# Batch 0's first norm as a scale spread by TensorE over x loaded channels first, with centring and modulation folded into the encoders

## The edit

x of batch 0 is passed a second time as `x_turned`, transposed on the host (channels first, 128 x 2048), and loaded by ScalarE's queue in four pieces of 256 KB into XT0. Statistics are still taken from X. For units 0 to 3 VectorE's `normed1`, TensorE's `turned` and ScalarE's `modulated` are gone. Instead TensorE's `rstd_rows(w)` multiplies rstd, broadcast along the free axis as the stationary operand, by the identity, which spreads the scale of each token over all partitions in PSUM, and VectorE's `scaled(w)` writes HT = that * XT0. Centring and modulation go into the weights: enc_q0 = centre @ (enc_q * (1 + ca)), with `q_shift` = enc_q^T sa as the bias of `queries`; likewise enc_v0 and `v_shift`, which `values` adds as a product with a row of ones for steps 0 to 7. ScalarE scales and copies these (`encoders`, `value_encoders`), TensorE multiplies them. `centre` moves next to `ident` in the constants.

TensorE begins with ten products of 128 x 512 bf16 on a zeroed tile `idle`, and has three more between rstd_rows(0) and the encoders. Loads: SP's queue issues x0 in two halves, x1 to x3, the second parts of the tables, x4 to x7, the third parts; ScalarE's issues the first parts and the four pieces of XT0. ScalarE's load of the gelu table goes from behind `queries(0)` to behind `queries(1)`. GpSimd's `normed1` of batch 1 no longer waits for `turned` of the unit four before.

```diff
-            for w in range(B * UNITS):
-                sp.dma_start(X[:, w * UT:(w + 1) * UT, :].rearrange("p k d -> p (k d)"),
-                             x[:, w * UT * D:(w + 1) * UT * D]).then_inc(x_loaded[w], 16)
+            load(0, UT // 2, x_begun)
+            load(UT // 2, UT // 2, x_loaded[0])
+            for w in range(1, UNITS):
+                load(w * UT, UT, x_loaded[w])
+            tables(1)
+            for w in range(UNITS, B * UNITS):
+                load(w * UT, UT, x_loaded[w])
+            tables(2)
...
             g = nc.gpsimd
+            g.memset(idle[:], 0.0).then_inc(idle_ready, 1)
             g.memset(W[:], 0.0).then_inc(cleared, 1)
...
-            for k in range(3):
-                act.dma_start(WE[:, w_cuts[k]:w_cuts[k + 1]], weights[:, w_cuts[k]:w_cuts[k + 1]]).then_inc(weights_loaded[k], 16)
-                act.dma_start(CO[:, c_cuts[k]:c_cuts[k + 1]], consts[:, c_cuts[k]:c_cuts[k + 1]]).then_inc(consts_loaded[k], 16)
+            act.dma_start(WE[:, 0:w_cuts[1]], weights[:, 0:w_cuts[1]]).then_inc(weights_loaded[0], 16)
+            act.dma_start(CO[:, 0:c_cuts[1]], consts[:, 0:c_cuts[1]]).then_inc(consts_loaded[0], 16)
+            for w in range(UNITS):
+                act.dma_start(XT0[:, w], x_turned[:, w * UNIT:(w + 1) * UNIT]).then_inc(xt_loaded[w], 16)
...
+            def encoders():
+
+                act.wait_ge(mod_ready, 1)
+                a.activation(enc_scaled[:, 0], we("enc_q"), ACT.Copy, scale=mod[:, 1, 0:1]).then_inc(enc_scaled_ready, 1)
+
+            def encoders_copied():
+
+                act.wait_ge(enc_product, 1)
+                a.activation(q_shift[:], pE1, ACT.Copy)
+                a.activation(enc_q0[:], pE, ACT.Copy).then_inc(enc_ready, 1)
...
-            act.wait_ge(mod_ready, 1)
-            modulated(0)
+            encoders()
             rstd_units(2, 1)
-            modulated(1)
+            encoders_copied()
             rstd_units(3, 1)
             queries(0)
+            queries(1)
             a.preload_act_table_set(GELU)
-            modulated(2)
-            queries(1)
-            modulated(3)
             queries(2)
             queries(3)
...
+            value_encoders()
             scores(0, 0)
             rstd_units(6, 2)
+            value_encoders_copied()
             act.wait_ge(gate_product, 1)
...
+            def scaled(w):
+
+                dve.wait_ge(xt_loaded[w], 16)
+                dve.wait_ge(spread, w + 1)
+                v.tensor_tensor(unit(HT, w).rearrange("p s (g q) -> p g s q", q=SQ),
+                                pT1[w].rearrange("p (g s q) -> p g s q", s=NS, q=SQ),
+                                XT0[:, w].rearrange("p (g s q) -> p g s q", s=NS, q=SQ), ALU.mult).then_inc(h_ready, 1)
...
             moments1(1)
-            normed1(0)
             dve.wait_ge(mod_product, 1)
             modulation(0)
             moments1(2)
-            normed1(1)
+            scaled(0)
             moments1(3)
-            normed1(2)
-            normed1(3)
+            scaled(1)
+            scaled(2)
+            scaled(3)
...
+            def kept_busy(count):
+
+                for _ in range(count):
+                    t.matmul(bank[4][:, :], idle[:, 0:P], idle[:], start=True, stop=True)
+
+            def rstd_rows(w):
+
+                pe.wait_ge(rstd1_ready, w + 1)
+                need(pe, h_ready, w - 1)
+                for c in range(UT):
+                    k = w * UT + c
+                    last = t.matmul(pT1[w][:, c * P:(c + 1) * P], rstd1[:, k:k + 1].to_broadcast([P, P]), ident,
+                                    start=True, stop=True)
+                last.then_inc(spread, 1)
+
+            def encoders():
+
+                pe.wait_ge(mod_ready, 1)
+                t.matmul(pE1, we("enc_q"), mod[:, 0, 0:1], start=True, stop=True)
+                pe.wait_ge(enc_scaled_ready, 1)
+                t.matmul(pE, co("centre"), enc_scaled[:, 0], start=True, stop=True).then_inc(enc_product, 1)
+
+            def value_encoders():
+
+                pe.wait_ge(enc_scaled_ready, 2)
+                t.matmul(pEV, co("centre"), enc_scaled[:, 1], start=True, stop=True)
+                t.matmul(pEV1, mod[:, 0, 0:1], we("enc_v"), start=True, stop=True).then_inc(enc_product, 1)
...
+            pe.wait_ge(idle_ready, 1)
+            kept_busy(10)
             modulation(0)
             pe.wait_ge(consts_loaded[0], 16)
-            turned(0)
-            turned(1)
+            rstd_rows(0)
+            kept_busy(3)
+            encoders()
+            rstd_rows(1)
             query_product(0)
-            turned(2)
+            rstd_rows(2)
             query_product(1)
-            turned(3)
+            rstd_rows(3)
             query_product(2)
             modulation(1)
             query_product(3)
...
             scores(1)
+            value_encoders()
             spectrum()
...
                     need(pe, v_copied, i)
+                    shifted = i < SB
+                    if shifted:
+                        pe.wait_ge(enc_ready, 2)
+                        t.matmul(pV.rearrange("p (s d) -> p s d", s=NS), co("row0")[0:1, :],
+                                 v_shift[:].rearrange("p (s d) -> p s d", s=1).to_broadcast([1, NS, D]),
+                                 start=True, stop=False)
```

More of the change, by code:

```diff
@@ L60 @@
 _at = 0
-for _n, _w in (("ident", P), ("head", NH), ("window", SPAN), ("minus_head", PQ), ("parity", 2 * PQ),
-               ("same_head", P), ("head_r", NH), ("row0", P), ("centre", D), ("cos", P), ("sin", P), ("msin", P),
+for _n, _w in (("ident", P), ("centre", D), ("head", NH), ("window", SPAN), ("minus_head", PQ), ("parity", 2 * PQ),
+               ("same_head", P), ("head_r", NH), ("row0", P), ("cos", P), ("sin", P), ("msin", P),
                ("cos_n", P), ("msin_n", P)):
@@ L75, with build @@
 WEIGHT_W = _at
-def build(nc, x, weights, consts, out):
+def build(nc, x, x_turned, weights, consts, out):
     ctx = ExitStack()
@@ L107, in build @@
         XN1 = sb("XN1", [P, UNITS, UNIT])
+        XT0 = sb("XT0", [P, UNITS, UNIT])
+        enc_scaled = sb("enc_scaled", [P, 2, D])
+        enc_q0 = sb("enc_q0", [P, D])
+        enc_v0 = sb("enc_v0", [P, D])
+        q_shift = sb("q_shift", [P, 1])
+        v_shift = sb("v_shift", [1, D])
+        idle = sb("idle", [P, 4 * P], BF16)
         XC1 = sb("XC1", [P, UNIT])
@@ L216, in build @@
         pmod = [bank[2][:, 0:4].rearrange("p (j b) -> p j b", b=B), bank[2][:, 8:12].rearrange("p (j b) -> p j b", b=B)]
+        pE = bank[5][:, 0:D]
+        pE1 = bank[5][:, D:D + 1]
+        pEV = bank[7][:, 0:D]
+        pEV1 = bank[7][0:1, D:2 * D]
         pF = bank[5][:, 0:D]
@@ L220, in build @@
         x_loaded = [sem(f"x_loaded{w}") for w in range(B * UNITS)]
+        x_begun = sem("x_begun")
+        xt_loaded = [sem(f"xt_loaded{w}") for w in range(UNITS)]
+        idle_ready = sem("idle_ready")
+        spread = sem("spread")
+        enc_scaled_ready = sem("enc_scaled_ready")
+        enc_product = sem("enc_product")
+        enc_ready = sem("enc_ready")
         weights_loaded = [sem(f"weights_loaded{k}") for k in range(3)]
@@ L709, in queries @@
                 a.activation(unit(Q, w), pQ1[w].rearrange("p (s r) -> p s r", s=NS), ACT.Relu,
-                             accum_out=sums[:, w // UNITS, 0, w % UNITS:w % UNITS + 1]).then_inc(q_ready, 1)
+                             bias=q_shift[:, 0:1] if w < UNITS else 0.0, accum_out=sums[:, w // UNITS, 0, w % UNITS:w % UNITS + 1]).then_inc(q_ready, 1)
             def scores(n, u):
@@ L715, in scores, with value_encoders_copied @@
                     a.activation(S[:, u % 2], pS[u % 2], ACT.Copy).then_inc(scores_copied, 1)
+            def encoders():
[6 more added lines that the diff above has]
+            def value_encoders():
+                act.wait_ge(weights_loaded[2], 16)
+                a.activation(enc_scaled[:, 1], we("enc_v"), ACT.Copy, scale=mod[:, 1, 0:1]).then_inc(enc_scaled_ready, 1)
+            def value_encoders_copied():
+                act.wait_ge(enc_product, 2)
+                a.activation(v_shift[:], pEV1, ACT.Copy)
+                a.activation(enc_v0[:], pEV, ACT.Copy).then_inc(enc_ready, 1)
             GELU = "gelu_and_others"
@@ L1334, in query_product @@
                 need(pe, q_ready, w - 1 if w < UNITS else w)
-                t.matmul(pQ1[w].rearrange("p (s r) -> p s r", s=NS), we("enc_q"), unit(HT, w),
+                if w < UNITS:
+                    pe.wait_ge(enc_ready, 1)
+                t.matmul(pQ1[w].rearrange("p (s r) -> p s r", s=NS), enc_q0[:] if w < UNITS else we("enc_q"), unit(HT, w),
                          start=True, stop=True).then_inc(qmm_ready, 1)
@@ L1415, in values @@
                     need(pe, v_copied, i)
+                    shifted = i < SB
[4 more added lines that the diff above has]
+                                 start=True, stop=False)
                     for s in range(NS):
```

(7 more changed lines are left out.)

34 lines of the change are left out of this document (19 added, 15 removed).

## The computation

```
mod = (silu(c) @ wmod)                          # sa, ca, ga, sb, cb, gb, one of each per batch
h = layernorm(x) * (1 + ca) + sa
q = relu(h @ enc_q); v = relu(h @ enc_v)        # 8 heads of 16
metric = softplus(base + 0.1 * mlp(mean of q over the tokens))   # one per batch
per head and token: weighted distances of q to the 64 tokens up to it, the 32 nearest,
    weights exp(-distance) over their sum, context = weights @ v, plus a small gated term
x = x + ga * ((q * context) @ decoder)
x = x + gb * (circulant-like product of (layernorm(x) * (1 + cb) + sb) + bias)
```

## The kernel as it stood

| | |
|---|---|
| median of 3 executions | 383.78 us (383.43 to 384.52) |
| the profiled execution | 383.94 us |
| its span, first to last instruction | 382.1 us |
| mean granted TensorE clock | 0.963 of 2.4 GHz |
| VectorE busy | 365.2 us, 96% |
| TensorE busy | 303.3 us, 79% |
| ScalarE, GpSimd busy | 273.0 us, 264.6 us |

### Profiler output for the unedited kernel

One profiled execution on the slowest core, in us unless ns is written; L12 is line 12 of the kernel. 1 busy time (PEld: TensorE's weight loads), 2 busy tenths in 40 slices (PEclk: granted clock), 3 DMA queues, 4 the chain that ended last, 5 costly groups with the idle time before them and its releaser, 6 DMA issues.

```text
span 382.1 us, 14663 instructions
## 1 busy us (share of the span) xinstructions
PE 303.3 (79%) x4868; PEld 212.3 (56%) x4868; DVE 365.2 (96%) x3216; ACT 273.0 (71%) x753; POOL 264.6 (69%) x363
## 2 busy tenths in 40 slices
PE   2887688796997969787887879697878878798874
PEld 1465355564664646555555657465555555475653
DVE  5699989999999999999999999999999999999966
ACT  2745776679796877777786867777777869677761
POOL 4267798957685767769495867677694959676752
PEclk9968998899999999999999999999999999999886
DMA  8200000000000000000000000000000000000000
GB/s 283 103 2 3 2 2 4 2 3 1 18 3 15 3 17 3 16 2 16 3 3 16 3 17 3 15 4 14 4 16 2 3 16 3 15 3 17 2 15 29
DMA packets 4539, 6.71 MB, mean 18 GB/s; under 512 B 496, under 2 KB 2928, under 8 KB 4464
## 3 DMA queue, kind: packets, MB, share of 16 engines
q1 hardware_dynamic: 3600, 4.20, 3.3%
q10 hardware_dynamic: 864, 1.59, 1.1%
HBM read 3.68 MB, written 2.10 MB: 15 GB/s over the span
## 4 chain that ended last, share of the span: by engine, by line
DVE 76%; PE 3%; ACT 3%; issue 2%; POOL 1%; DVEq 0%; POOLq 0%; ACTq 0%
DVE R L1136 45%; DVE top L1133 22%; DVE first L1133 7%; PE bank L1445 1%; POOL Y L478 0%; PE bank L1440 0%; ACT Y L765 0%; ACT Y L771 0%; PE bank L1629 0%; PE bank L1589 0%; DVE half_r L1216 0%; PE bank L1418 0%; POOL W L490 0%; PE bank L1617 0%; ACT WT L790 0%
## 5 line engine op out<-in xcount | busy, mean ns | idle before, releaser
L1136 DVE MATCH_REPLACE8 R<-top,R 128x67 f32<-128x67 f32 x764 | 153.3, 211 | 0.0
L1133 DVE MAX8 top<-R 128x8 f32<-128x67 f32 x764 | 116.0, 212 | 0.0
L490 POOL TENSOR_TENSOR W<-Y,U 128x268 f32<-128x268 f32 x63 | 47.6, 755 | 83.2 <-issue 78.0
L1426 PE MATMUL bank<-CO,W 128*128 128x128 f32 x252 | 42.1, 291 | 47.8 <-POOL W L490 47.7
L472 POOL TENSOR_TENSOR A<-Q,HM 128x512 f32<-128x512 f32 x63 | 67.9, 1078 | 2.4 <-DVE MH L1063 1.9
L765 ACT ACTIVATE Y<-Y,eps 128x268 f32<-128x268 f32 x64 | 33.3, 521 | 39.3 <-POOL Y L478 39.1
L777 ACT ACTIVATE U<-R,eps 128x268 f32<-128x268 f32 x63 | 32.8, 521 | 38.0 <-DVE R L1136 37.8
L1426 PEld LDWEIGHTS bank<-CO,W 128*128 128x128 f32 x252 | 26.9, 142 | 57.8 <-POOL W L490 56.1
L1136 DVE MATCH_VALUE_LOAD R<-top,R 128x8 f32 x764 | 58.5, 77 | 0.0
L1136 DVE MATCH_REPLACE8 R<-first,S 128x67 f32<-128x67 f32 x256 | 51.4, 211 | 0.0
L1388 PEld LDWEIGHTS bank<-Q,A 128*32 128x32 f32 x2048 | 40.2, 113 | 13.3 <-issue 1.0
(11 more groups left out here) (196 smaller groups left out, 598.7 us busy)
## 6 DMA issues: line engine op xcount, KB each, us to landing
X<-x SPq DMA_DIRECT2D x8, 256.0 KB, 7.3
out<-OUT SPq DMA_DIRECT2D x14, 128.0 KB, 1.7
WE<-weights ACTq DMA_DIRECT2D x1, 369.5 KB, 6.0
WE<-weights ACTq DMA_DIRECT2D x1, 320.0 KB, 7.9
CO<-consts ACTq DMA_DIRECT2D x1, 320.0 KB, 8.8
CO<-consts ACTq DMA_DIRECT2D x1, 281.5 KB, 6.9
WE<-weights ACTq DMA_DIRECT2D x1, 193.0 KB, 3.9
out<-LOUT SPq DMA_DIRECT2D x1, 128.0 KB, 1.7
```

Source lines behind the costliest of these rows:

```text
L490: g.tensor_tensor(frame, Y[:, u % 2], U[:, u % 2], ALU.mult).then_inc(weights_ready, 1)
L1133: v.max(found[:, k], src[:, u % 2, k]).then_inc(top8_found, 1)
L1136: v.match_replace(R[:, u % 2, k], found[:, k], src[:, u % 2, k], TAKEN).then_inc(marked if r < ROUNDS - 1 else group_taken, 1)
L1426: last = t.transpose(pW[u % 2][:, k], W[:, u * GB + k], ident)
```

## A guess before measuring

VectorE, busy 96% of the span, was taken to bound the kernel, so the first MAX8's start counts. The fourth `queries` comes 2.0 us earlier: 383.94 - 2.0 = 381.9 us, range 380.9 to 383.9.

## On the chip

The edit hardly moved the run time (-0.4%).

The changed kernel takes 382.43 us in the median of 20 executions (380.69 to 385.31), the kernel before 384.14 us (383.18 to 385.31) in as many; the ratio is 0.996 with a 95% interval of 0.9942 to 0.9979, some 1.5 us. That is faster by a little over what can be told from no change, and 0.5 us above the forecast of 381.9. A second set of 12 executions, further down, has a ratio of 0.9985, and its interval (0.996 to 1.0009) takes in no change, so the gain is about 1 to 1.5 us and barely clear of noise. The profiled execution took 381.62 us, 379.7 of it span.

A forecast was written before the change was run, and what follows sets the result against it.

The forecast's parts named there:

- What bounds it: Whole kernel: VectorE, busy 96%, bounds it; each us off the first MAX8's start (26.27 us) is one off the whole.
- The loads: Setup loads: XT0 shares bandwidth with x, so x1 comes 1.5 us later, at 6.8, x2 at 8.1; -0.8 to +1.0 us.
- Up to the first query product: Setup: first query product starts at 10.7 us instead of 11.69, with one added wait, for the folded encoder weights.
- The chain of TensorE from there: Setup after the first query product: TensorE never waits, spreads take 0.95 us; fourth `queries` at 16.95, 2.0 us earlier.
- What moves behind it: After the fourth `queries`: gate_abs keeps 0.45 us of cover; eight shift products of 1.1 us on TensorE cost nothing.
- (a): Setup: products on zeros bring 2.4 GHz by about 9 us, held until the fourth product; 381.0 to 382.9; chance 0.56.
- (b): Setup: the clock dips or comes late; `queries` at 18.0 at worst with a dip, 382.5 to 383.5; chance 0.22.
- (c): Setup: the clock stays at 1.2 GHz to 15.8 us, heavier spreads paid at it; +1.2 us, 385.1; chance 0.09.
- (d): Setup: x1 to x3 land 1 us later still, shifting the first query product by it; 382.9; chance 0.10.
- (e): A new wait (gate_abs past its cover, or `w1_4`) eats 0.5 to 2 us of the 2.0; 383.2; chance 0.03.
- the side that had 0.68: Whole kernel: faster by more than the 0.3% (1.15 us) that can be told from no change; chance 0.68.
- the side that had 0.22: Whole kernel: within the 0.3% (1.15 us) that can't be told from no change; chance 0.22.

The follow-up runs named there:

- x-first: The changed kernel with x1 and x2 in halves over both queues ahead of XT0's pieces, the last two of these on SyncE's queue: 384.18 us, ratio 0.9969.
- first bf16 version: The changed kernel with x-first loads and the shift row as two one-pass bf16 products instead of one fp32 product: 381.67 us, ratio 0.9953.

## Review

### Why the prediction was right or wrong, point by point

**What bounds it**: right. The time moved with the start of the first MAX8, and then with waits that arose later.

**The loads**: the mechanism was right, its size 0.5 us short. x1 was forecast at 6.8 and taken at 7.28 and 7.45 in the two profiles, x2 was forecast at 8.1 and held VectorE until 9.05 in the first; in the second VectorE came to it at 8.76 and did not wait. Before the change x1 was there by 6.12; now VectorE waited 1.24 us for it. In this the trace agrees with the Trainium skill, "DMA: Bandwidth & Descriptors", section "Issuing engines are not separate DMA queues", by which loads issued by different engines run interleaved on the same DMA engines.

**Up to the first query product**: forecast 10.7, measured 11.28 and 10.98. The wait that ended last is the one that the prediction named: the copy of the folded weights (enc_q at 10.87), which stands on ScalarE behind rstd(2) and so behind the late moments of x2. `scaled` took 0.66 to 0.69 for the forecast 0.7. At 13.37 it ran beside GpSimd's squares (13.42) and both kept their times, 0.69 and 1.04. That agrees with the Trainium skill, "SBUF — State Buffer", section "Who interferes with whom", on instructions with at most one SBUF input; the page excepts VectorE's 2-port modes, an exception that the prediction left out. `w1_4` has one SBUF input as well; it took 0.18 us with GpSimd idle and 1.06 beside it in the earlier trace rows, so "one SBUF input" alone does not protect an instruction.

**The chain of TensorE from there**: forecast 6.2 us from the first product to the fourth `queries`, measured 5.94. A spread took 0.9 us start to start (12.21 to 13.10), as costed. The fourth `queries` at 17.22 and 16.92 against 16.95, the first MAX8 at 24.66 and 24.36 against 24.3. That they lie so near is in part luck: in the first profile the shorter chain (0.3) made up half of what the loads had lost (0.6).

**What moves behind it**: gate_abs kept its cover; it ended at 26.11, and the first gate operation came at 28.56. No new wait came between 25 and 60 us, the span that the prediction watched; it came at 92. The step that failed is "a 512-column fp32 product (1.1 us), eight times, is on TensorE, which is idle 21% of the span, 4 us of the 21 us that four groups take; nothing". The 1.1 us was right and the nothing was not. The 21% is an average over stretches at either clock. In the stretch at half clock TensorE's products take nearly twice the time; TensorE is busy 95% there, falls behind VectorE, and the product (2.07 us) lies on the chain that VectorE waits for. Alone it cost 0.5 us in the median of the kernel before. The x-first executions with a 13.7 us stretch at half clock in step 3 took 2.5 us more, of which some 2.0 are the groups that waited. No execution of that group was profiled with the changed kernel's own loads; that its nine are the same is inferred from the same mean clock and time. Whether this is also the 0.5 us between forecast and median is open: the 23 executions outside that group have a median of 382.2 and all 32 one of 382.66, which would fit, but taking the product out (382.64) or making it cheap (382.5) with the same loads brought the median no lower than 382.5.

**Rivals.** (a) held in both profiles of the changed kernel, where the whole chain ran at 2.4 GHz. (b), the clock that dips or comes late, is seen in the kernel before with fillers (low again by 9.45 us), and in two profiles of versions of the changed kernel with the same fillers, where the clock was up only by the second spread; it cost them little, the fourth `queries` at 17.33 and 17.35, where (b) had 18.0 at worst. (c) was not met with fillers; without them its mechanism was there, the spreads at 2.05 and 1.91 us, and it cost the whole gain though not more, as the clock rose before 13.6. (d) was partly true, by 0.5 us. (e) named a new wait as what would eat the gain and looked for it in gate_abs and `w1_4`; the wait that did come is from a part that was listed and dismissed.

**The numbers.** 382.43 lies in 380.9 to 383.9, and the gain of 0.4% is on the side that had 0.68; in the second set (0.15%) it would be on the side that had 0.22. The profiled execution, 381.62, is below the forecast though its setup was 0.4 us slower than forecast: that is the luck of group 0 and of the end.

### What to carry to other kernels

In this kernel an engine that isn't the bound had its reserve only by stretches, and at half clock TensorE had hardly any: before work is put on TensorE "for nothing", take its busy time in the stretches at half clock, not its share of the span. A change that turns vector work into matmuls in a short setup and products on zeros that bring the clock up belong together; here either one alone gained 0.5 us or nothing, and both about 1.5. Where the median of a kernel sits between two groups of executions, a profile of one from each group, read by when each group of work starts, finds the cause sooner than more timings.

### What the runs showed of the hardware

- A product over one partition, fp32, 512 columns wide, costs as much as one over 128 partitions (a query product, 1.10 us at 2.4 GHz, 1.91 at 1.2): 1.12 us and 2.07 us for two records. As two bf16 products it was 0.60 and 1.03 us.
- The same ten products on zeros from 1.31 us did not bring the clock up at the same time. They took 4.17 and 3.76 us in the two profiles of the changed kernel and 4.45 in the x-first one. Of the ten profiles of the changed kernel and its versions with fillers, the first spread took 1.14 us in eight and 2.05 us in two, and both of those two had 4.45 us for the ten products, as five of the eight had. In the kernel before with fillers the clock was down again by 9.45 us after a wait of 1.62 us.
- How two queues share is not fixed: with the same order of loads the half of x2 on ScalarE's queue, issued at 2.14, landed after 6.5 us in one execution and after 4.9 us in another.
- VectorE's threshold on 128 x 512 in SBUF took 0.56 us in the changed kernel, where it started between two GpSimd instructions, and 1.12 and 1.51 us beside GpSimd (before, and in the first bf16 version), while an instruction with one input in PSUM took 0.69 beside GpSimd.
